# Sparse attention by gathers on one core: no fills between a block's gathers, no unread products in its steps

**Profile.** How to read it: one execution, slowest core, us unless ns; L and a number is a source line. 1 busy time by engine, 2 the same in 40 slices (tenths; PEclk the granted TensorE clock), 3 DMA queues, 4 the chain that set the end, 5 groups by cost and what they waited for, 6 DMA issues and landing times.

```text
span 931.2 us, 17728 instructions
## 1 busy us (share of the span) xinstructions
PE 837.1 (90%) x5742; PEld 489.5 (53%) x5742; DVE 679.2 (73%) x1979; ACT 508.3 (55%) x1463; POOL 492.2 (53%) x738
## 2 busy tenths in 40 slices
PE   6867999999999999999999998778989987889786
PEld 3334556565556565656565654445549532535353
DVE  1879899788698998999899986413222279686864
ACT  5455756654567788877877854434432244243231
POOL 4620038877757777777777777777410425202120
PEclk9768999999999999999999986857597999899898
DMA  7310122222101111111111111191025200000000
GB/s 246 73 23 1 30 49 57 46 54 48 36 20 28 29 24 31 26 24 30 27 26 26 29 24 29 23 256 24 21 75 162 54 18 0 1 0 12 11 1 23
DMA packets 59642, 39.98 MB, mean 43 GB/s; under 512 B 27072, under 2 KB 51360, under 8 KB 59424
## 3 DMA queue, kind: packets, MB, share of 16 engines
q1 hardware_dynamic: 44064, 23.40, 10.0%
q0 software_dynamic: 12800, 14.15, 7.6%
q10 hardware_dynamic: 2688, 1.31, 0.5%
HBM read 33.31 MB, written 5.55 MB: 42 GB/s over the span
## 4 chain that ended last, share of the span: by engine, by line
PE 51%; POOL 17%; DVE 12%; issue 10%; ACT 6%; DMA 2%; SPq 0%; POOLq 0%; DVEq 0%; ACTq 0%
POOL G L621 11%; PE psK L745 6%; PE psI L655 6%; PE psS L1753 3%; PE psK L641 3%; PE psP L807 3%; ACT R L903 2%; PE psP L814 2%; PE psS L781 2%; PE psP L796 2%; POOL spacer L620 2%; PE psS L784 2%; POOL w_first L621 2%; DVE G L1971 2%; PE psM L718 1%
## 5 line engine op out<-in xcount | busy, mean ns | idle before, releaser
L621 POOL DMA_INDIRECT G<-key_rows,idx x284 | 284.6, 1002 | 180.0 <-DVEq L1142 82.6
L655 PE MATMUL psI<-kiT,qiT 64*128 64x512 f32 (+5 forms) x320 | 91.7, 595 | 16.1 <-ACT R L903 15.8
L641 PE MATMUL psK<-cst 128*128 128x512 bf16 x315 | 93.7, 408 | 4.9 <-ACT KT L1007 4.9
L1031 ACT ACTIVATE PT<-psP 128x256 f32<-128x256 f32 x128 | 48.4, 378 | 88.5 <-PE psP L814 86.4
L999 ACT ACTIVATE PR<-PR,rinv 128x208 f32<-128x208 f32 x128 | 58.7, 459 | 69.6 <-DVE rinv L1319 69.3
L1115 DVE SCALAR_TENSOR_TENSOR SC<-R,w_i,SC 128x512 f32<-128x512 f32 (+5 forms) x120 | 78.4, 654 | 5.5 <-ACT R L903 2.6
L1145 DVE MAX8 top<-SC 128x8 f32<-128x128 f32 (+15 forms) x64 | 78.5, 1226 | 2.3
L903 ACT ACTIVATE R<-psI 128x512 f32<-128x512 f32 (+5 forms) x160 | 73.3, 510 | 11.5 <-PE psI L655 10.0
L1147 DVE FIND_INDEX8 idxf<-top,SC 128x8 uint32<-128x128 f32 (+15 forms) x64 | 78.3, 1223 | 0.0
L1259 DVE TENSOR_TENSOR G<-G,rank_tab 128x256 f32<-128x256 f32 x75 | 31.1, 415 | 55.2 <-DMA G<-key_rows,idx 55.1
L1548 POOL TENSOR_SCALAR rstd<-mv 128x4 f32<-128x4 f32 x12 | 3.1, 256 | 128.8 <-DVE mv L1944 128.8
(11 more groups left out here) (348 smaller groups left out, 1887.6 us busy)
## 6 DMA issues: line engine op xcount, KB each, us to landing
G<-key_rows,idx POOLq DMA_INDIRECT x284, 2.5
rtmp<-idx_rows SPq DMA_DIRECT2D x32, 128.0 KB
xslots<-zrow SPq DMA_DIRECT2D x4, 320.0 KB, 9.2
SC<-xslots SPq DMA_DIRECT2D x8, 160.0 KB
yslots<-SC ACTq DMA_DIRECT2D x8, 160.0 KB, 2.6
V<-val_rows SPq DMA_DIRECT2D x15, 80.0 KB
xr<-in_x SPq DMA_DIRECT2D x1, 1024.0 KB, 9.4
qiT<-in_w_gate SPq DMA_DIRECT2D x4, 256.0 KB, 4.5
```

The lines of the kernel that those rows point to most:

```text
L621: pool.indirect_dma_start(ring[o % RING][:, g % GPB, DR:], None, key_rows, bass.IndirectOffsetOnAxis(ap=idx[:, t, g:g + 1], axis=0),).then ...
L641: pe.matmul(ps[:, :].rearrange("p (a n) -> p a n", a=2), warm_w, warm_x, start=True, stop=True, skip_group_check=True)
L655: pe.matmul(psI[i][:, 0:w], lhs, kiT[64 * i:64 * i + 64, CH * c:CH * c + w], start=True, stop=True).then_inc(s["i_mm"], 1)
```

**Starting point.**

| | us |
|---|---|
| median of 3 runs | 932.55 (932.08 to 933.81) |
| the profiled execution | 933.06 |
| its span | 931.2 |
| TensorE busy | 837.1 (90%) |
| VectorE busy | 679.2 (73%) |
| GpSimd busy | 492.2 (53%) |
| the gathers (L621, three groups by buffer) | 284.6 for the 284 into G, 48.5 for the 48 into w_first |
| unread products into psK (L641) | 93.7 for 315 |
| last scatter of rows starts (L445) | 692.2 |

**Computes.**

```python
I = jnp.einsum('bths,h->bts', relu(einsum('bthd,bsd->bths', q_i, k_i)), idx_w)
I = jnp.where(local[None], jnp.inf, I)           # the 64 nearest are always in
I = jnp.where(causal[None], -jnp.inf, I)
_, idx = jax.lax.top_k(I, 96)
key_c = (c_kv @ W_uk)[bi, idx]; value = (c_kv @ W_uv)[bi, idx]
key_r = _pope((x @ W_kr)[bi, idx], angles_k[None, None, :, :])
scores = (einsum(q_c, key_c) + einsum(q_r, key_r)) * scale
out = (softmax(scores) @ value) @ W_out
x = _layernorm(x + out)
# then: 32 experts of capacity 80 (top 1), a gated mix of shifted rows, 8 experts (top 2)
```

**Change tried.** The fill and the wait for it between two gathers of a block are taken out, and so are the unread products ahead of the transposes of the keys and of the probabilities in gathered blocks. The unread products behind the last block (`WARM_TAIL`) and those of later layers stay.

```diff
-SPACE = 64
-WARM_TILE, WARM_K, WARM_P, WARM_T = 10, 2, 1, 0
...
                             if g % GPB == 0 and o >= RING:
                                 pool.wait_ge(s["pv"], ring_block[o - RING] + 1)
-                            if g % GPB:
-                                link(pool.memset(spacer[:, :], 0.0))
                             pool.indirect_dma_start(
                                 ring[o % RING][:, g % GPB, DR:], None, key_rows,
...
                         pe.wait_ge(s["lT_cp"], NT // 4)
-                    keep_warm(psK, WARM_TILE if b == 2 else WARM_K)
                     pe.wait_ge(s["g_rot"], ring_order(n) + 1)
...
                         pe.wait_ge(s["o_cp"], n - 1)
-                    if n // NB not in ONE_HOT:
-                        keep_warm(psP, WARM_P if n + LAG_T < NT * NB else WARM_T)
                     pe.wait_ge(s["p_nrm"], n + 1)
```

More of the change, by code:

```diff
@@ L294, in program @@
         rank_tab = sb("rank_tab", [P, 2, 2, HALF])
-        spacer = sb("spacer", [P, SPACE])
         raw = sb("raw", [P, HALF + 1])
```

**Outcome.** The kernel now needs 2.5% less time.

| | before | after |
|---|---|---|
| median, us | 933.18 (932.08 to 934.33, 4 runs) | 910.62 (904.27 to 912.09, 4 runs) |
| ratio | | 0.9745, 95% interval 0.9697 to 0.9793 |
| span of the profiled execution, us | 931.2 | 908.1 |
| last scatter starts, us | 692.24 | 668.93 |
| from there to the end of the span, us | 239.0 | 239.2 |

The change took 22.6 us away. The forecast was 924 us, 9 us less than before, with a range of 896 to 958: right in direction, and less than half of the size. All of the difference lies ahead of the last scatter, and the page of after names another owner of the chain that ended last. These are the busy times of after, its granted clock in 40 slices, and its chain.

What follows compares the result with a forecast made beforehand. GpSimd's chain of gathers was taken to bound about 130 to 692 us. Start 257, plus 337, 60 for the last two tiles and a tail of 30 gave 684 against 692, so 924 us, range 896 to 958.

Steps and rivals of the forecast that it cites:

- GpSimd's gathers set the end, and a fill lengthens them: From about 130 to 692 us GpSimd's gathers are the bound; removing fills saves 0.7 us a block, 5.7 a tile.
- All 11 gathered tiles' fills delay the last gather, 62 us: Over 11 tiles from 130 to 657 us, removing fills shortens the gather chain by some 62 us by the last gather.
- always busy: Between about 130 and 692 us, GpSimd fills every stretch, its gathers running to the end of the attention.
- Fills alone are worth at most 28 us: Tiles 5 to 13 already move at about 34 us; only tiles 14 and 15 wait for gathers, at 48.
- a tail of 30: Last term of the sum to the 684 us, after start 257, 337 and 60: 30 us.
- The lower clock gives back 30 us over tiles 5 to 13: Without the unread products the clock is near 0.8; nine tiles take 37 to 38 us instead of 34, some 30 back.
- The clock costs nothing of its own in tiles 14 and 15: Tiles 14 and 15 still gain despite the lower clock, at about 30 us each instead of 48.
- The other side: Clock stays near 0.6 without products; TensorE-bound steps of 5.3 us, 42 a tile; about 965 us; slower given 0.38.

**Why the forecast was right in direction and too small in size.**

**The main cause.** The time fell by 22.6 us because GpSimd's chain of gathers, which set the end of the attention, is shorter without the fills: the scatter behind its last gather starts at 626.73 us instead of 659.69. With the fills alone taken out the kernel took 894.9 us instead of 932.4, 37.5 us less. Taking out the unread products gave 15.8 us of that back (910.6 instead of 894.9): TensorE fell to half clock in the last two tiles, where it was busy without a gap, and one transpose of the keys took 428 ns there instead of 279. Each edit has its sign whatever the other is: with the fills kept, taking the products out cost 6.5 us.

Below, a tile's mark is the start of the one VectorE product that opens its queries.

**GpSimd's gathers set the end, and a fill lengthens them: right.** I had 0.7 us a block and 5.7 a tile; the traces show 5.3 a tile. From the first gather of tile 8 to the scatter behind the last one GpSimd took 383.2 us before and 346.2 without fills, 5.45 of them in a new wait: 42.5 us in eight tiles. A second fill in each gap added 0.21 us to it and moved the scatter behind the last gather by 42.8 us.

**All 11 gathered tiles' fills delay the last gather, 62 us: wrong, with no effect on the sum.** The gathers of tile 8 wait for that tile's indices, in both kernels. With fills in the gathers of the tiles ahead of this wait and nowhere else the kernel took 895.2 us, as with none. I had read "always busy" from stretches of 20 and 30 us, and one idle time of 6.43 us disappeared in them. Eight tiles of 5.3 us are 42; a new wait for tile 14's indices took 5.45 back (GpSimd is idle for 5.75 us before the first gather of tile 14 at 541.14 us, where 0.30 is usual), the first gather of tile 8 started 1.2 us later, and the scatter behind the last gather came 35.9 us earlier. All of this holds only while the wait exists: with two fills in a gap the tiles ahead of it overran it by 5.5 us.

**Fills alone are worth at most 28 us, since tiles 14 and 15 can only come down from 48 to 34 us: too small by 10.** Measured were 37.5. I gave tile 15 the pace of a tile in whose steps VectorE still looks for indices, and it has none left to look for (it is busy for 8.4 of 30 us from 600 to 630 us). From tile 14's mark to tile 15's the kernel without fills takes 33.6 us instead of 48.0 (14.4 less, as I had it), but from tile 15's mark to the last scatter 77.5 instead of 100.7, which is 23.2 less. In the sum I then used 30 us for each of the last two tiles and a tail of 30, 36 us less than before for the two, close to the 37.5, though the reason for 30 wasn't given.

**The lower clock gives back 30 us over tiles 5 to 13: this is the term that failed.** I had tiles 5 to 13 at 37 to 38 us instead of 34 at a clock near 0.8. The clock did fall, but to 0.90 on the mean from 300 to 540 us, and it cost next to nothing: tiles 7 to 13 take 34.3 us each after and 34.2 with the products and no fills. I had averaged a fast step of 4.1 us with a slow one of about 6 and so made TensorE the limit in the slow part. The measured limit is VectorE, at 93% busy over the stretch: with most of the replacements left out of its top-k (so that other indices are found) and the products out, the tiles came at 31.5 us; with the products kept they stayed at 34.1, since there TensorE itself is 98% busy at full clock. Two limits stand nearly level at 34 us: TensorE's with the products, VectorE's without them. What the early part did cost is 3.3 us at tile 14's mark (547.93 instead of 544.63), 2.9 of them there by tile 7 (308.04 instead of 305.16). That is a rough figure: kernels with the same early part had tile 14's mark up to 3 us apart (542.2 to 545.1 us).

**The clock costs nothing of its own in tiles 14 and 15: the missing term.** I had these two tiles at about 30 us each and let the lower clock act on the tiles before them alone. Once VectorE has no indices to find and the gathers come fast, TensorE is the one left, and there its clock is 0.50. In the kernel after it is busy for 30.00 of 30 us from 580 to 610 us; with the products kept and no fills the clock is 1.00 from 570 to 600. From tile 14's mark to the last scatter the kernel after takes 121.0 us and the one with the products 111.2. Without fills and with the products in tiles 12 to 15 alone the kernel took 896.4 us, no more than a us or two above having them all.

Put together: I had tile 14 start 31 us later than before and the rest of the attention 39 us shorter (36 in the last two tiles, 3 behind them), 8 us less in all. Measured, after against before, tile 14's mark is 4.4 us later (547.93 instead of 543.50) and the way from there to the last scatter 27.7 us shorter (121.0 instead of 148.7), 23.3 less in all. So the middle was 27 us too dear and the end 11 us too cheap, and the second error hid part of the first. Of the 13.5 us that the profiled spans of the kernels without fills, with and without the products, lie apart, 3.3 are ahead of tile 14's mark and 9.8 between it and the last scatter.

**The other side (965 us, TensorE-bound at a clock near 0.6 throughout):** it didn't come. The clock was at half for the last two tiles, not for all of them.

The Trainium skill, page "Perfetto Trace Analysis", section "DMA Instruction — SWDGE (GPSIMD)", says that such an instruction's end in a profile is the end of writing its descriptors, not of the transfer. The trace agrees: a gather is mostly 0.94 us on GpSimd and lands 2.5 us after its issue, and the next one starts 0.30 us after the first one's end, so the transfers overlap. This is why a gap on GpSimd, not the 2.5 us, was the price of a fill.

**What to carry to other kernels.**

Price a clock drop against the engine that sets the pace of that stretch, with the busy share as it is once the padding (the unread products) is gone: with VectorE at 93% to 97%, a TensorE at 0.9 of its clock cost under 1 us a tile, and the same TensorE at half clock cost 10 us in the two tiles where nothing else was left to wait for. Test padding by place, not all or none: products kept only in the last four tiles took 896.4 us, against 894.9 with all and 910.6 with none, and half of the larger group in the last two tiles gave 885.8 us, 9 less than all. Before adding up a cost over a chain, look for the one place where the chain waits for something else: what lies ahead of it, here the fills of four tiles, is free as long as that wait doesn't vanish.

**What the runs showed of the hardware.**

TensorE can be busy without a gap in the profile and stay at half clock. Without the products it did so from 580 to 640 us, at 30.00 and 29.94 of 30 us busy and a clock of 0.50, and with the products in the early tiles alone from 570 to 600 us (30.00 of 30, 0.50). The same steps with the unread products among them ran at 1.00, with 29.80 of 30 busy. What in the products holds the clock, their bf16, their 512 columns or only their number, wasn't tried. The Trainium skill, page "TensorE: Matmul & The Clock Gate", section "Part 1: The HAM clock gate (the "warmup" mystery)", knows a full level that sustained busy time releases and a half level after idle time. The stretches agree on the two levels (1.00 and 0.50, that is 2.4 and 1.2 GHz), but in them the busy share of the profile doesn't tell which of the two is granted.

A small fill between two indirect DMAs costs less than the gap around it: the gap with one fill is 0.44 us, or mostly 0.73 ahead of a block's last gather, the gap without is 0.30, and a second fill adds 0.21. Gathers of 128 rows issued without anything between them, 32 in a row at best 1.25 us apart, were no slower: 0.994 us on the mean, 1.002 before. Why the gap is 0.73 and not 0.44 ahead of a block's last gather stays open.
